# A decoder layer: the first layer norm folded into centred qkv weights, and the down weights rounded on GpSimd

**Profile.** The page is one execution under the profiler, slowest core; times in us unless marked ns, Lnnn a source line. Parts: engine busy times, 40 slices in busy tenths (PEclk is TensorE's granted clock), DMA queues, the critical chain, the costliest instruction groups (busy, mean ns, idle before and its releaser), DMA issues.

```text
span 115.2 us, 1679 instructions
## 1 busy us (share of the span) xinstructions
PE 89.8 (78%) x509; PEld 65.8 (57%) x509; DVE 99.2 (86%) x193; ACT 80.7 (70%) x179; POOL 59.6 (52%) x89
## 2 busy tenths in 40 slices
PE   3954999999999998999759992463779466496980
PEld 3834658478986876899538770322343333154960
DVE  0359699999999999999986989999958999999942
ACT  3117977788199879789968898891944785956730
POOL 7056894006912986777878923508143816513040
PEclk9999999999999999999999999655555997555589
DMA  3899980000000007011130000000001010002012
GB/s 74 244 388 336 273 257 0 0 6 0 0 3 3 0 2 275 29 46 46 33 117 10 6 0 0 0 0 0 0 0 46 3 46 25 26 3 91 0 46 91
DMA packets 8403, 7.26 MB, mean 63 GB/s; under 512 B 1565, under 2 KB 7786, under 8 KB 8394
## 3 DMA queue, kind: packets, MB, share of 16 engines
q1 hardware_dynamic: 7466, 6.79, 18.9%
q0 software_dynamic: 192, 0.36, 0.9%
q10 hardware_dynamic: 736, 0.00, 0.4%
HBM read 5.74 MB, written 1.42 MB: 62 GB/s over the span
## 4 chain that ended last, share of the span: by engine, by line
PE 51%; DVE 22%; issue 9%; ACT 9%; DMA 5%; SPq 1%; DVEq 0%; ACTq 0%
PE psum L480 9%; PE psum L517 6%; PE psum L619 5%; DMA wqkv_sb<-n_L_attn_weight_qkv_dram 5%; PE psum L505 5%; PE psum L565 4%; PE psum L493 4%; PE psum L459 3%; PE psum L666 3%; PE psum L686 3%; PE psum L627 2%; DVE x_sb L1186 2%; DVE t_sb L1207 2%; DVE x_sb L1162 2%; ACT qtT L784 2%
## 5 line engine op out<-in xcount | busy, mean ns | idle before, releaser
L426 POOL TENSOR_TENSOR area<-area,wsb_gu 128x704 f32<-128x704 f32 (+1 forms) x9 | 13.6, 1512 | 16.5 <-DVE qt L1239 9.3
L565 PE MATMUL psum<-qguT,qxT 128*128 128x352 bf16 x64 | 15.6, 394 | 0.3 <-ACT qxT L784 0.3
L619 PE MATMUL psum<-qwdT,qtT 128*128 128x256 bf16 x48 | 9.2, 349 | 6.7 <-ACT qtT L784 6.7
L397 POOL TENSOR_SCALAR wgu_sb<-wgu_sb,w_inv 128x256 f32<-128x256 f32 x11 | 7.3, 686 | 8.3 <-ACT w_big L787 8.3
L888 ACT ACTIVATE area<-area,z_scale 128x704 f32<-128x704 f32 (+1 forms) x9 | 7.2, 810 | 5.7 <-DVE area L1197 5.6
L480 PE MATMUL psum<-wqkvT,z1T 128*128 128x384 f32 (+1 forms) x32 | 10.6, 487 | 0.0
L565 PEld LDWEIGHTS psum<-qguT,qxT 128*128 128x128 bf16 x64 | 7.2, 118 | 5.6 <-ACT qxT L784 0.7
L619 PEld LDWEIGHTS psum<-qwdT,qtT 128*128 128x128 bf16 x48 | 4.9, 117 | 9.4 <-ACT qtT L784 8.0
L1197 DVE TENSOR_TENSOR area<-psum,wsb_gu 128x704 f32<-128x704 f32 (+1 forms) x9 | 7.2, 805 | 3.2 <-PE psum L565 3.2
L431 POOL TENSOR_TENSOR x_sb<-o,x_sb 128x256 f32<-128x256 f32 x7 | 5.0, 726 | 8.8 <-DVE o L1248 6.4
L493 PE MATMUL psum<-ident,area 128*128 128x128 f32 x80 | 9.6, 278 | 0.0
(11 more groups left out here) (133 smaller groups left out, 250.0 us busy)
## 6 DMA issues: line engine op xcount, KB each, us to landing
out_dram<-x_sb SPq DMA_DIRECT2D x8, 128.0 KB, 1.7
wd_sb<-in_L_ffn_w_down_dram SPq DMA_DIRECT2D x2, 352.0 KB, 5.9
wsb_gu<-scale_rows SPq DMA_DIRECT2D x2, 352.0 KB, 3.5
wgu_sb<-in_L_ffn_w_gate_dram SPq DMA_DIRECT2D x1, 640.0 KB, 8.0
wgu_sb<-in_L_ffn_w_up_dram SPq DMA_DIRECT2D x1, 640.0 KB, 5.9
x_sb<-in_x_dram SPq DMA_DIRECT2D x2, 256.0 KB, 3.5
x_sb<-in_x_dram SPq DMA_DIRECT2D x1, 512.0 KB, 7.1
ctx_sb<-in_ctx_dram SPq DMA_DIRECT2D x1, 512.0 KB, 8.6
```

Of the source, the lines that this page charges most:

```text
L397: gp.tensor_scalar(wgu_sb[:, i, :], wgu_sb[:, i, :], w_inv[:, i:i + 1], 1.0, ALU.mult, ALU.mult).then_inc(w_val_ready, 1)
L426: gp.tensor_tensor(sg[:, n % 2, lo:hi], sg[:, n % 2, lo:hi], wsb_gu[:, 1, lo:hi], ALU.mult).then_inc(sg_scaled, 1)
L565: last = pe.matmul(bank[FFN_BANKS[a][k]][:, 0:FH], qxT[:, n, c, :], qguT[:, c, a, k * FH:(k + 1) * FH], start=(c == 0), stop=(c == KC - 1))
L619: last = pe.matmul(bank[b][:, 0:HID], qtT[:, n % 2, t, :], qwdT[:, t, :], start=(t == 0), stop=(t == FT - 1))
```

**Timings so far.**

- median of 3 runs: 116.17 us (116.11 to 116.31)
- the profiled execution's own time: 117.06 us
- its span in the profile: 115.2 us
- TensorE matmul busy: 89.8 us (78%)
- VectorE busy: 99.2 us (86%)
- ScalarE busy: 80.7 us (70%)
- GpSimd busy: 59.6 us (52%)
- chain that ended last: PE 51%, DVE 22%, issue 9%, ACT 9%, DMA 5%

**Computes.**

```python
def _layernorm(x, axis=-1, eps=1e-05):
    m = jnp.mean(x, axis=axis, keepdims=True)
    v = jnp.var(x, axis=axis, keepdims=True)
    return (x - m) / jnp.sqrt(v + eps)

# x: (4, 256, 256) = (seq, batch, hidden); 16 heads of 16, 4 key-value heads
qkv = x.reshape(-1, hidden) @ weight_qkv.T              # x: the first layer norm's output
scores = jnp.einsum('bhqd,bhkd->bhqk', q, k) * scale    # causal over seq = 4
attn = jnp.einsum('bhqk,bhkd->bhqd', jax.nn.softmax(scores), v)
out = attn @ weight_proj.T

def _qlinear(qx, scale_x, scale, W, idx, out_idx=None):  # fp8 feed-forward
    Wr = W[:, idx]
    w_scale = jnp.max(jnp.abs(Wr), axis=1, keepdims=True) / FP8_MAX
    qw = _fp8(Wr / w_scale)                              # rounded weights
    y = qx * scale_x @ (qw * w_scale).T * scale
...
x = x + attn(_layernorm(x))            # causal attention over seq
x = x + xattn(_layernorm(x), ctx)      # context energies, softmax, applied to x
x = x + ffn(_layernorm(x))             # gate, up, silu, down (704 wide), all fp8
```

**Modification.** The first layer norm is no longer applied to x. Each qkv weight row is centred (256 times the row, less its sum), and x is transposed as it was loaded. The inverse deviation, with the factor 256 in it, is put on keys and values as ScalarE copies them, and for the queries it is the scale of the exponential, now one instruction for each query position. The qkv weights are issued from ScalarE's queue, before the index; the context and its weights come ahead of the gate weights. GpSimd rounds the down weights in three passes, in place of VectorE's two; VectorE takes the gate maxima after the query-key scores. The warm-up matmuls go from 8 to 5. Banks of psum and the order of the front follow.

```diff
+            act.dma_start(wqkv_sb[:, :, :], w_qkv.rearrange("(t p) i -> p t i", p=P)).then_inc(wqkv_in, 16)
...
                 gp.wait_ge(stats1_ready, h + 1)
+                gp.tensor_scalar(veps[:, 0, sl], mv[:, sl, 1], HID ** 2, EPS * HID ** 2, ALU.mult, ALU.add
+                                 ).then_inc(veps1_ready, 1)
                 gp.tensor_tensor(rstd[:, 0, sl], veps[:, 0, sl], neg_half[:, :], ALU.pow).then_inc(rstd1_ready, 1)
...
+                gp.tensor_scalar(q_scale[:, sl], rstd[:, 0, sl], SCALE, 1.0, ALU.mult, ALU.mult).then_inc(q_scale_ready, 1)
...
+            gp.wait_ge(wd_scaled, KC)
+            gp.wait_ge(wd_over_scale, KC)
+            gp.tensor_scalar(wd_big, wd_big, M_LEAST, 1.0, ALU.max, ALU.mult).then_inc(wd_limited, 1)
+            gp.wait_ge(wd_limited, 1)
+            gp.tensor_tensor(wd_val, wd_big, wd_val, ALU.add).then_inc(wd_summed, 1)
...
             over_scale(0)
+            gp.wait_ge(wd_summed, 1)
+            gp.tensor_tensor(qwd[:, :, 0:FF], wd_big, wd_val, ALU.subtract).then_inc(qwd_ready, 1)
             context_probabilities()
...
-            pe.wait_ge(wqkv_in, 16)
+            inputs_T(0, (6, 7), 0)
             for c in range(KC):
                 for r in range(QKV // P):
+                    if c == 0:
+                        pe.wait_ge(wqkv_centred, r + 1)
                     last = pe.transpose(bank[4 + c][:, r * P:(r + 1) * P], wqkv_sb[:, r, c * P:(c + 1) * P], ident[:, :])
                 last.then_inc(wT_ps, 1)
-            norm_T(0, (6, 7), 0)
-            norm_T(0, (6, 7), 1)
+            inputs_T(0, (6, 7), 1)
...
-            def normalise(h):
-
-                act.wait_ge(shift1_ready, h + 1)
-                for n in range(h * SEQ, h * SEQ + 3):
-                    act.activation(z1_sb[:, n, :], x_sb[:, n, :], ACT.Identity, bias=shift[:, n:n + 1],
-                                   scale=rstd[:, 0, n:n + 1]).then_inc(z1_ready[0], 1)
+            def centre():
+
+                act.wait_ge(wqkv_summed, 1)
+                for r in range(QKV // P):
+                    act.activation(wqkv_sb[:, r, :], wqkv_sb[:, r, :], ACT.Identity, bias=wqkv_negsum[:, r:r + 1],
+                                   scale=float(HID)).then_inc(wqkv_centred, 1)
...
+                if s == 0:
+                    act.wait_ge(rstd1_ready, h + 1)
+                act.wait_ge(qkv_ps, n + 1)
+                copy(kv_sb[:, n, :], bank[QKV_BANKS[h][s]][:, HID:QKV], scale=rstd[:, 0, n:n + 1]).then_inc(kv_out, 1)
...
+                for q in range(1, SEQ):
+                    n = h * SEQ + q
+                    act.activation(e_sb[:, h, q - 1], sc[:, h, q - 1], ACT.Exp, scale=q_scale[:, n:n + 1]).then_inc(exp_done, 1)
...
+            centre()
+            pair_out(xT, 0, 0, (6, 7), xT_ps, xT_out)
+            queries_keys_values_T(0)
+            queries_keys_values_T(1)
+            pair_out(xT, 0, 1, (6, 7), xT_ps, xT_out)
+            keys_values(0, 0)
+            keys_values(0, 1)
+            down_over_scale(0)
...
+            query_key_value_sums()
             statistics(0)
-            down_weights()
+            down_scales()
+            statistics(1)
             query_key(0)
+            gate_up_maxima(0)
             step(gate_up_maxima(1))
             weight_scales(0, WT)
```

More of the change, by code:

```diff
@@ L39, in decoder_layer_kernel @@
     EPS = 1e-5
-    WARM_UP_START, WARM_UP_FFN, WARM_UP_LAST = 8, 6, 3
+    WARM_UP_START, WARM_UP_LAST = 5, 3
     FP8_MAX = 448.0
@@ L67, in decoder_layer_kernel @@
         x2_sb = x1_sb
[L68 to L71, removed]
+        dev_sb = sb("dev_sb", [P, NT, HID])
+        xT = sb("xT", [P, KC, NT * P])
+        x1T = xT
         ctx_sb = sb("ctx_sb", [P, SEQ * CTXT, CD])
@@ L96, in decoder_layer_kernel @@
         sc_inv = sb("sc_inv", [P, HALVES, QS, HEADS])
-        attT = z1_sb[:, :, :].rearrange("p n i -> p (n i)").rearrange(
+        attT = dev_sb[:, :, :].rearrange("p n i -> p (n i)").rearrange(
             "p (h c t) -> p h c t", h=HALVES, c=KC)
@@ L103, in decoder_layer_kernel @@
         squares = sb("squares", [P, NT, HID], BF16)
+        q_scale = sb("q_scale", [P, NT])
         veps = sb("veps", [P, 3, NT])
@@ L106, in decoder_layer_kernel @@
         neg_half = sb("neg_half", [P, SEQ])
-        neg_mean = sb("neg_mean", [P, NT])
+        wqkv_negsum = sb("wqkv_negsum", [P, QKV // P])
         z_negstep = sb("z_negstep", [P, NT])
-        shift = sb("shift", [P, NT])
         fp8_div = sb("fp8_div", [P, 2])
@@ L125, in decoder_layer_kernel @@
         w_big = sb("w_big", [P, WT, HID], BF16)
-        wd_big = w_big[:, 0:FT, :].rearrange("p t i -> p (t i)")[:, 0:KC * FF].rearrange("p (t i) -> p t i", t=KC)
-        wd_val = sb("wd_val", [P, KC, FF])[:, :, :]
         qgu = sb("qgu", [P, WT, HID], BF16)
@@ L148, in decoder_layer_kernel @@
         t_big = sb("t_big", [P, 2, FF], BF16)
+        wd_val, wd_big = t_sb[:, :, :], t_big[:, :, :]
         t_max = sb("t_max", [P, NT])
@@ L214, in decoder_layer_kernel @@
         qwdT_stored, qwdT_in = sem("qwdT_stored"), sem("qwdT_in")
+        wd_limited, wd_summed, qwd_ready = sem("wd_limited"), sem("wd_summed"), sem("qwd_ready")
         gate_summed, z_summed = sem("gate_summed"), sem("z_summed")
@@ L220, in decoder_layer_kernel @@
                              "y_ready"))
-        ln1_step, rstd1_ready, shift1_ready, veps2_ready, veps3_ready, rstd2_ready, rstd3_ready = (
-            sem(n) for n in ("ln1_step", "rstd1_ready", "shift1_ready", "veps2_ready", "veps3_ready", "rstd2_ready", "rstd3_ready"))
+        veps1_ready, rstd1_ready, veps2_ready, veps3_ready, rstd2_ready, rstd3_ready = (
+            sem(n) for n in ("veps1_ready", "rstd1_ready", "veps2_ready", "veps3_ready", "rstd2_ready", "rstd3_ready"))
         var_ready = [sem("var2_ready"), sem("var3_ready")]
         sc_masked, sg_scaled, o_scale_ready = (sem(n) for n in ("sc_masked", "sg_scaled", "o_scale_ready"))
-        z1_ready = [sem("z1_first3"), sem("z1_last")]
-        z_part, dev_ready = sem("z_part"), sem("dev_ready")
-        (wT_ps, ctxT_ps, z1T_ps, qkT_ps, qkv_ps, energy_ps, qwT_ps, attT_ps, proj_ps,
+        q_scale_ready = sem("q_scale_ready")
+        wqkv_summed, wqkv_centred, dev_ready = sem("wqkv_summed"), sem("wqkv_centred"), sem("dev_ready")
+        (wT_ps, ctxT_ps, xT_ps, qkT_ps, qkv_ps, energy_ps, qwT_ps, attT_ps, proj_ps,
          x1T_ps, w_row_ps, xm_ps, probsT_ps, qxT_ps, gate_ps, up_ps, qtT_ps, down_ps) = (
-            sem(n) for n in ("wT_ps", "ctxT_ps", "z1T_ps", "qkT_ps", "qkv_ps", "energy_ps",
+            sem(n) for n in ("wT_ps", "ctxT_ps", "xT_ps", "qkT_ps", "qkv_ps", "energy_ps",
                              "qwT_ps", "attT_ps", "proj_ps", "x1T_ps", "w_row_ps", "xm_ps", "probsT_ps",
                              "qxT_ps", "gate_ps", "up_ps", "qtT_ps", "down_ps"))
-        (wT_out, ctxT_out, z1T_out, qkT_out, kv_out, xexp_done, exp_done, w_val_ready,
+        (wT_out, ctxT_out, xT_out, qkT_out, kv_out, xexp_done, exp_done, w_val_ready,
          w_big_ready, qwT_out, attT_out, x1T_out, w_row_out, z_val_ready, z_big_ready, qxT_out, silu_done,
          t_val_ready, t_big_ready, qtT_out, probsT_out, pv0_ready, x1_out, wd_scaled) = (
-            sem(n) for n in ("wT_out", "ctxT_out", "z1T_out", "qkT_out", "kv_out", "xexp_done",
+            sem(n) for n in ("wT_out", "ctxT_out", "xT_out", "qkT_out", "kv_out", "xexp_done",
                              "exp_done", "w_val_ready", "w_big_ready", "qwT_out",
@@ L272, in _ @@
             load_x(sp, 0, 2, SEQ, x_in[1])
-            sp.dma_start(wqkv_sb[:, :, :], w_qkv.rearrange("(t p) i -> p t i", p=P)).then_inc(wqkv_in, 16)
             for t in range(KC):
@@ L276, in _ @@
             load_x(sp, 1, 0, SEQ, x_in[2])
+            sp.dma_start(wx_sb[:, 0, :], w_q).then_inc(wx_in, 16)
+            sp.dma_start(wx_sb[:, 1, :], w_k).then_inc(wx_in, 16)
+            sp.dma_start(bx_sb[:, 0:1], b_q.rearrange("(p w) -> p w", w=1)).then_inc(wx_in, 16)
+            sp.dma_start(bx_sb[:, 1:2], b_k.rearrange("(p w) -> p w", w=1)).then_inc(wx_in, 16)
+            sp.dma_start(ctx_sb[:, :, :], ctx_feat.rearrange("s (t p) c -> p (s t) c", p=P)).then_inc(ctx_in, 16)
             whole = (FT - 1) * P
@@ L280, in _ @@
             sp.dma_start(wgu_sb[FLAST:P, FT - 1, :], w_up[0:UP_FIRST, :]).then_inc(wgu_in[0], 16)
[L281 to L285, removed]
             sp.dma_start(wproj_sb[:, :, :], w_proj.rearrange("(t p) i -> p t i", p=P)).then_inc(wproj_in, 16)
@@ L329, in _, with inverse_deviation_1 @@
             gp.wait_ge(consts_ready, 6)
-            def normalise(h):
+            def inverse_deviation_1(h):
                 sl = slice(h * SEQ, (h + 1) * SEQ)
                 gp.wait_ge(stats1_ready, h + 1)
-                gp.tensor_scalar(veps[:, 0, sl], mv[:, sl, 1], EPS, 1.0, ALU.add, ALU.mult).then_inc(ln1_step, 1)
-                gp.tensor_scalar(neg_mean[:, sl], mv[:, sl, 0], -1.0, 1.0, ALU.mult, ALU.mult).then_inc(ln1_step, 1)
```

(88 more changed lines are left out.)

**Effect.** The kernel now needs 1.4% more time.

The changed kernel takes 118.4 us (median of four, 117.22 to 119.5) where the kernel before takes 116.24 us (median of four, 116.11 to 117.13). The ratio is 1.0143, with a 95% interval of 1.0102 to 1.0183; it compares fast executions alone, the one of 119.5 us counts as slow, and so it is smaller than the 1.9% between the medians. By the medians the changed kernel is slower by about 2 us. The execution profiled first was its fastest, 117.22 us with a span of 115.4 us; the one profiled of the kernel before took 117.06 us, 0.8 above its median.

A forecast was written before the change was run, and what follows sets the result against it. It took TensorE's path to the first projection, then VectorE, as the bound. Products up to 2.7 us sooner, less 1.75 for gate maxima, left about 1 us; the sum was 116.2 - 1.1 = 115.1 us, range 113.8 to 116.6.

The forecast's parts named there:

- the 3.40 us of rounding: Down weights on VectorE: it loses the two rounding passes of 1.62 and 1.78 us, counted as 3.40 us.
- The step that failed: GpSimd's three passes of 1,408 elements: by estimate 5 to 9 us in all, held by its waits of 8.32 and 4.77.
- The way to the slow side that the prediction named: GpSimd's passes stretch beside VectorE, gate scaling starts late, VectorE waits: about 117.0 us; chance of slower 0.20.
- the gate maxima left that wait: VectorE's gate maxima, 1.75 us, move from before the key-value wait to behind the query-key scores.
- The first qkv matmul: Front, on TensorE: starts near 10.7 us instead of 12.08, 1.3 us sooner.
- the products were to gain 2.7 us at best: Query-key products on VectorE that wait for keys: start about 2.7 us sooner at best.
- where the forecast had 1: Gate and up scales: about 1 us left after the gate maxima's 1.75, inherited by cross-attention maxima, second scores and feed-forward.

**Why the prediction was wrong.**

- **The outcome.** 115.1 us was predicted, in a range of 113.8 to 116.6, with 0.71 for faster. The changed kernel takes 118.4 us against 116.24, 1.4% slower (interval 1.0% to 1.8%); timed again it took 118.22 us, 1.9% slower (1.2% to 2.6%).

- **The main cause: VectorE stands still while GpSimd rounds.** GpSimd's three passes over 1,408 elements took 4.96, 2.88 and 2.87 us. VectorE's score subtraction grew beside the first from 0.36 to 2.88 us, a scale of 11 numbers beside the second from 0.17 to 0.68, and the gate sum (the first pass that rounds the gate weights) beside the third from 1.74 to 3.39. That is 2.52 + 0.51 + 1.65 = 4.68 us on the engine that bounds this stretch, more than the 3.40 us of rounding that it was spared. With the three passes left out, and so these weights not rounded at all, the rows went back to 0.36, 0.17 and 1.75 us and the kernel to 115.07 us, 3.3 us less. With only the rounding moved to GpSimd in the kernel before, and its front as it was, five of six executions took 118.08 to 118.93 us, 1.8 to 2.7 us more than the median of the kernel before. The sixth, the only one traced, took 116.57 us: it had 2.8 us of holds, and a front that ended 1.24 us sooner than in the profile of the kernel before.

- **The step that failed** is the one that counted these passes as 5 to 9 us of GpSimd's own idle time, which its waits of 8.32 and 4.77 us would hold, and so put their cost to VectorE at nothing, without a reason. The passes took 10.7 us, and the waits nearly held them: GpSimd began to scale the gate weights at 26.28 us in the first profile (117.22 us) and at 27.25 in a usual execution (118.06 us), against 27.04 before. What the sum left out was the engine next to it, and there the cost was the 4.68 us above. The way to the slow side that the prediction named, at 0.20, was that gate scaling starts late and VectorE waits for it. That did not happen: it named the two engines, but the wrong route.

- **The rounding was worth less than 3.40 us where it stood.** In the kernel before, ScalarE had copied the last keys at 18.24 us, and VectorE ended its rounding at 18.12. The three query-key products took 2.67 us after that and ended at 20.72; without the rounding the last of them, 1.23 us, could have ended at about 19.5. So by estimate about 1.2 us of the 3.40 could show there; the rest had filled a wait. The run with only the rounding moved bears this out: VectorE reached the score maximum (`sc_max`) 2.45 us sooner, 1.24 of them by its front, which leaves 1.2. The prediction saw that the gate maxima left that wait for a place behind the scores, where their 1.65 us count in full, and not that most of the rounding had been as free. Put back on VectorE behind the scores, where nothing is waited for, the rounding cost its full 3.2 us and VectorE reached the context sums (`xa_inv`, the reciprocals of the cross attention's sums) 0.8 us later than before; that kernel took 118.56 us, part of which is a fall of TensorE's clock in it.

- **The front came sooner, and by more than was forecast.** The first qkv matmul was forecast at 10.7 us and started at 9.02, and the products were to gain 2.7 us at best. The score maximum behind them began at 18.01 us in the first profile and at 18.99 in a usual execution, against 23.46 before: the mechanism was right and the gain too small. The balance of the usual execution is then, in VectorE's times: 4.47 us sooner at the score maximum, less 1.65 for the gate maxima, 2.52 for the subtraction and 0.50 for the scale gives 0.2 us later at the scales (26.61 against 26.40); 1.65 more at the gate sum gives 1.86 us later at the context sums (38.44 against 36.58). The 115.07 us without the passes is near the predicted 115.1, but by other terms: there VectorE reached the context sums 2.2 us sooner (34.38), where the forecast had 1.

- **The port that the two engines share.** The Trainium skill, page "SBUF — State Buffer", section "Who interferes with whom", says that a VectorE instruction with two inputs in SBUF contends with a GpSimd instruction that reads SBUF, that the one issued second waits until the first has finished, and that reductions on this chip never contend. The trace agrees: the subtraction and the gate sum have two such inputs and came second, the gate sum ended 1.62 us after the pass beside it, and the reductions kept their lengths (the gate maxima 3.13 us beside two passes, 1.75 + 1.48 before). The hold by the first pass ended 0.76 us ahead of that pass's recorded end, which the rule doesn't explain. The scale of 11 numbers has one tensor input and was held to the end of the second pass too, so the case of two inputs doesn't cover it.

- **A fall of TensorE's clock behind the front was not the reason.** In the changed kernel the granted clock stayed at 1.00 from 20 to 70 us, also in an execution of 118.06 us, and five idle multiplications in each of TensorE's two waits brought no gain (119.24 us).

- **What stays open.** The first 16 qkv matmuls took from 4.58 to 6.05 us in three profiles of the changed front, the last with the idle multiplications added behind them, and everything behind them moves along. That is the scatter of 117.2 to 119.5 us in part. In the slowest of the three the granted clock was 0.50 while the wide ones among them took 0.85 us each, and 1.00 when they took 0.49; why the clock rises sooner in one execution than in another was not tried. Of the kernel before only one execution was traced, 0.8 us above the median, so the balance above holds for these two executions, and where its 0.8 us lie is not known. In the pair profiled first the delay of 0.89 us at the context sums shrinks to 0.12 at the last row: in the kernel before, the last chain of that execution runs through two groups of idle multiplications (1.28 and 1.39 us) at a granted clock of 0.50. By the medians the delay does not shrink.

**What to carry to other kernels.**

Work moved from a busy VectorE to an idle GpSimd is priced by what VectorE does meanwhile: look which of its instructions with two SBUF inputs, or small scalings, fall beside the long passes, and count each as waiting until the pass ends. Before work is taken off the busiest engine, ask whether it stood in a wait there; a busy row that ends as its successor's input arrives is worth only what its successor can gain (here about 1.2 of 3.40 us). And a front that comes sooner is only worth what the engine behind it has left to do before its own next bound.

**What the hardware showed that was not expected.**

- A VectorE instruction of 0.36 us took 2.88 us beside one GpSimd pass, while reductions beside the same pass kept their length.
- GpSimd's pass of maximum and multiplication over 128x1408 in bf16 took 4.96 us; twice 128x704 in f32, with two multiplications, took 1.69. For this pass the f32 one was a third of the price.
- In the kernel with the rounding back on VectorE, the granted clock of TensorE fell from 1.00 to 0.50 while it waited 2.95 us, and 38 transposes took 7.36 us; with idle multiplications in that wait the clock stayed and they took 4.77.
- The same 16 qkv matmuls took between 4.58 and 6.48 us in kernels with the same front. The wide ones took 0.85 us each at a granted clock of 0.50 and 0.49 at 1.00; in four other profiles of that front, where 1.00 was on record throughout, the first wide ones took up to 0.85 us as well.
